# Batch 0's query stack built on TensorE, a second K-parts buffer, and projections placed between the first maxima

**Profiler page.** The page is one execution under the profiler, slowest core; times in us unless marked ns, Lnnn a source line. Parts: engine busy times, 40 slices in busy tenths (PEclk is TensorE's granted clock), DMA queues, the critical chain, the costliest instruction groups (busy, mean ns, idle before and its releaser), DMA issues.

```text
span 314.0 us, 6422 instructions
## 1 busy us (share of the span) xinstructions
PE 236.7 (75%) x2262; PEld 184.5 (59%) x2262; DVE 196.3 (63%) x548; ACT 142.7 (45%) x326; POOL 135.5 (43%) x147
## 2 busy tenths in 40 slices
PE   0198423778998989999697974985618999999960
PEld 0187222456877877777476653653416888888740
DVE  4859400928575777767954676278853555565586
ACT  1245502156675758494443744453304555554310
POOL 8971504105056564756306049002047477774200
PEclk9999985959999999999879895869557999999996
DMA  6905997989999695939569421030003222330153
GB/s 151 243 25 164 144 176 150 218 162 188 253 152 250 109 256 99 261 61 249 89 105 175 142 73 49 9 115 13 0 21 99 64 95 80 84 104 7 31 181 104
DMA packets 41063, 38.86 MB, mean 124 GB/s; under 512 B 4363, under 2 KB 37143, under 8 KB 41032
## 3 DMA queue, kind: packets, MB, share of 16 engines
q1 hardware_dynamic: 39112, 34.19, 51.8%
q0 software_dynamic: 1920, 4.27, 4.8%
HBM read 29.50 MB, written 9.92 MB: 126 GB/s over the span
## 4 chain that ended last, share of the span: by engine, by line
PE 54%; DVE 23%; DMA 10%; issue 3%; SPq 3%; ACT 3%; POOL 2%; POOLq 0%; ACTq 0%; DVEq 0%
PE bank L1233 12%; PE bank L931 5%; PE bank L956 5%; DVE negm L1364 5%; PE bank L902 5%; PE bank L948 5%; PE bank L920 4%; DMA k_parts<-kp 4%; PE bank L1256 4%; PE bank L979 3%; DMA x_all<-in_x_dram 3%; PE bank L939 2%; DMA cx<-in_ctx_dram 2%; PE bank L1260 2%; PE bank L1243 2%
## 5 line engine op out<-in xcount | busy, mean ns | idle before, releaser
L1364 DVE TENSOR_REDUCE negm<-bank 100x1 f32<-100x361 f32 x128 | 63.1, 527 | 47.4 <-PE bank L931 47.1
L739 ACT ACTIVATE probs<-bank 128x400 f32<-128x400 f32 x96 | 45.7, 509 | 25.1 <-PE bank L948 24.1
L931 PE MATMUL bank<-kst,qst 115*100 115x361 bf16 x128 | 38.3, 346 | 4.5 <-DVE negm L1364 3.4
L623 POOL TENSOR_TENSOR kr<-kf,kp 128x361 f32<-128x361 f32 x16 | 13.9, 870 | 61.4 <-ACT kp L715 61.4
L948 PE MATMUL bank<-qst,kst 115*128 115x100 bf16 x384 | 33.8, 220 | 3.1 <-ACT qst L731 2.8
L1233 PE MATMUL bank<-w_experts,xTb 128*128 x120 | 32.4, 407 | 0.4 <-issue 0.4
L948 PEld LDWEIGHTS bank<-qst,kst 115*128 115x128 bf16 x384 | 24.8, 104 | 12.2 <-ACT qst L731 4.4
L920 PE MATMUL bank<-wkv_part,ct_part 128*128 128x256 f32 x144 | 23.5, 308 | 10.9 <-ACT kp L715 10.0
L664 POOL DMA_INDIRECT xg<-xn_rows,row_in x20 | 21.6, 1078 | 22.4 <-DVE row_in L1584 16.6
L1591 DVE TENSOR_TENSOR hid<-bank,sil 128x256 f32<-128x256 f32 (+1 forms) x28 | 11.9, 424 | 24.6 <-ACT sil L779 24.5
L902 PE MATMUL bank<-ct_part,wkv_part 128*128 128x362 f32 x96 | 20.9, 368 | 8.4 <-DVE ct_part L1359 4.3
(11 more groups left out here) (180 smaller groups left out, 473.8 us busy)
## 6 DMA issues: line engine op xcount, KB each, us to landing
kst<-k_parts SPq DMA_DIRECT2D x32, 270.8 KB, 5.4
w_experts_raw<-in_L_ffn_w_dram SPq DMA_DIRECT2D x24, 256.0 KB, 5.0
k_parts<-kp SPq DMA_DIRECT2D x16, 270.8 KB, 6.1
qst<-q_parts SPq DMA_DIRECT2D x14, 200.0 KB, 6.8
cx<-in_ctx_dram SPq DMA_DIRECT2D x8, 256.0 KB, 6.7
yb<-expert_rows SPq DMA_DIRECT2D x8, 200.0 KB
kst<-k_parts SPq DMA_DIRECT2D x16, 90.2 KB, 6.2
q_parts<-qp SPq DMA_DIRECT2D x4, 300.0 KB, 4.7
```

Of the source, the lines that this page charges most:

```text
L623: gp.tensor_tensor(kr[:, m, :], kf[:, m, :], kp[:, m, 0, :], ALU.subtract).then_inc(s_gp, 1)
L739: act.activation(probs[g % 2][:, c, :], s_bank[c][:, 0:GQ], ACT.Exp, scale=SCALE).then_inc(s_exp, 1)
L931: pe.matmul(bank[banks[h]][0:SQ, 0:SK], queries(b, 0, ROWS, h), kst[b.odd][0:ROWS, h, 0:SK], start=True, stop=True).then_inc(s_m_mm, 1)
L1364: ve.tensor_reduce(negm[:, h:h + 1, 0], bank[banks[h]][0:SQ, 0:SK], AX_X, ALU.max, negate=True).then_inc(s_m_rd, 1)
```

**Starting point.**

| | before |
|---|---|
| median of 3 runs | 316.71 us (313.64 to 316.73) |
| profiled execution | 315.78 us, span in the trace 314.0 us |
| PE busy | 236.7 us (75%) |
| DVE busy | 196.3 us (63%) |
| ACT busy | 142.7 us (45%) |
| POOL busy | 135.5 us (43%) |
| chain that ended last | PE 54%, DVE 23%, DMA 10% |

**Task.**

```python
def _L0_xattn_ref(x1, x2, Wq, bq, Wk, bk, Wv, bv, Wo, bo):
    Q = split_heads(x1 @ Wq + bq, SQ)     # x1: layernorm(x), 8 x 100 x 256
    K = split_heads(x2 @ Wk + bk, SK)     # x2: ctx_1024, 8 x 361 x 256
    V = split_heads(x2 @ Wv + bv, SK)
    scores = jnp.einsum('bhqd,bhkd->bhqk', Q, K) / jnp.sqrt(jnp.asarray(HEAD_DIM, Q.dtype))
    attn = jax.nn.softmax(scores, axis=-1)
    ctx = jnp.einsum('bhqk,bhkd->bhqd', attn, V)
    ctx = ctx.transpose(0, 2, 1, 3).reshape(B, SQ, D_MODEL)
    return ctx @ Wo + bo

x = x + _L0_xattn_ref(_layernorm(x), ctx_1024, ...)
x = x + _L0_ffn_ref(_layernorm(x), ...)
```

**Change tried.** For batch 0 a 0/1 matrix `select` picks each head's parts out of `qp` by matmuls and ScalarE puts the result into `qst`; only batches 1 to 3 of the first half still go through DRAM. K of batch 1 gets a parts buffer of its own. SyncE's order changes: the load of batch 3's context stands ahead of the stores of batch 2's K, and the store and stack of the second half of the queries follow the K stacks of iteration 0. The second query half, V of batch 1 and K of batch 2 are projected between the maxima of batch 0, which use two banks in place of four. The load of x is split in two, and the zeros of the first stack's shift rows are written by VectorE.

```diff
@@ -141,6 +141,8 @@
         middle = wb_at + 3 * ONE
         qst = [place(middle, "qst0", [ROWS, H, HALF], BF16)]
+        select = place(middle + 2 * H * HALF, "select", [P, PARTS, HM, ROWS + 1], BF16)
+        kp_ahead = place(middle + 2 * H * HALF + 2 * PARTS * HM * (ROWS + 1), "kp_ahead", [P, KC, PARTS, SK], BF16)
         cx = [place(middle + 2 * ONE + i * 4 * TC * D, f"cx{i}", [P, TC, D]) for i in range(2)]
...
@@ -431,6 +438,15 @@
             return qst[b.n // HB][first:last, heads, cols]
+        def kp_of(b):
+            return kp_ahead if b.n == 1 else kp
+
+        def kp_free(b):
+            return 16 * (b.n - (b.n in (1, 2)))
+
+        def shift_bank(b, m):
+            return first_mt_bank if b.n == 0 and m == 0 else mt_bank[m]
+
         def weight_parts(e):
...
@@ -471,11 +487,12 @@
                              qp[:, :, m, cols]).then_inc(d_q[half], 16)
             def stack_q_parts(half):
-                cols = slice(half * HALF, (half + 1) * HALF)
+                built = 0 if half else SQ
+                cols = slice(half * HALF + built, (half + 1) * HALF)
                 sp.wait_ge(d_q[half], 16 * KC)
                 for part, copies, first in RUNS:
                     for k in range(copies):
-                        sp.dma_start(qst[half][first + k:first + copies * HD:copies, :, :],
+                        sp.dma_start(qst[half][first + k:first + copies * HD:copies, :, built:HALF],
                                      q_dram[part, :, cols].rearrange("(h d) t -> d h t", d=HD)).then_inc(d_qst[half], 16)
@@ -503,7 +520,8 @@
                 sp.dma_start(xn_dram[first * SQ:last * SQ, :].rearrange("(b q) d -> q b d", q=SQ),
                              xn[:, first:last, :]).then_inc(d_xn, 16)
-            sp.dma_start(x_all[:, :, :], x.rearrange("b q d -> q b d")).then_inc(d_x, 16)
+            for first, last in ((0, 96), (96, SQ)):
+                sp.dma_start(x_all[first:last, :, :], x[:, first:last, :].rearrange("b q d -> q b d")).then_inc(d_x, 16)
             sp.wait_ge(s_const, 2)
@@ -520,25 +538,21 @@
             sp.wait_ge(s_kones, 6)
             store_k(at(0), 0)
+            store_k(at(0), 1)
+            stack_k(at(0), 0)
             store_q(0, 0)
-            store_k(at(0), 1)
+            store_k(at(1), 0)
             store_q(0, 1)
-            stack_k(at(0), 0)
+            stack_k(at(0), 1)
+            store_k(at(1), 1)
             stack_q_parts(0)
-            stack_k(at(0), 1)
-            store_k(at(1), 0)
-            store_k(at(1), 1)
             stack_k(at(1), 0)
             stack_k(at(1), 1)
+            load_ctx(at(3))
             store_k(at(2), 0)
             store_k(at(2), 1)
-            for m in range(KC):
-                store_q(1, m)
-            load_ctx(at(3))
             def iteration(i, weights):
-                if i.n == 0:
-                    stack_q_parts(1)
                 if i.n + 4 < B:
@@ -547,6 +561,10 @@
                 load_weights(weights)
                 stack_k(i.plus(2), 1)
+                if i.n == 0:
+                    for m in range(KC):
+                        store_q(1, m)
+                    stack_q_parts(1)
             for n, e in enumerate((E, 0, 1, 2, 3, 4)):
@@ -588,9 +606,8 @@
                 gp.memset(kst[i][ONES:ROWS, :, 0:SK - 1].bitcast(F32), pair_of_ones).then_inc(s_kones, 1)
             gp.wait_ge(s_kones, 6)
-            for q in qst:
-                gp.memset(q[ONES:ONES + PARTS, :, :].bitcast(F32), 0.0).then_inc(s_noshift, 1)
-            gp.wait_ge(s_noshift, 2)
+            gp.memset(qst[1][ONES:ONES + PARTS, :, :].bitcast(F32), 0.0).then_inc(s_noshift, 1)
+            gp.wait_ge(s_noshift, 1)
             def rstd_of(round_, batches):
...
@@ -703,16 +720,16 @@
                 for m in range(KC):
                     act.wait_ge(s_q_mm, KC * half + m + 1)
-                    act.activation(qf[:, m, cols], q_bank[half][m][:, 0:HALF], ACT.Identity, bias=bq_col[:, m:m + 1])
-                    act.activation(qp[:, 0, m, cols], q_bank[half][m][:, 0:HALF], ACT.Identity,
+                    act.activation(qf[:, m, cols], q_bank[m][:, 0:HALF], ACT.Identity, bias=bq_col[:, m:m + 1])
+                    act.activation(qp[:, 0, m, cols], q_bank[m][:, 0:HALF], ACT.Identity,
                                    bias=bq_col[:, m:m + 1]).then_inc(s_qf, 1)
             def evacuate_k(b, m):
                 wait_count(act, s_kp, KC * (b.n - 1) + m + 1)
-                wait_count(act, d_k[m], 16 * b.n)
+                wait_count(act, d_k[m], kp_free(b))
                 act.wait_ge(s_k_mm, KC * b.n + m + 1)
                 act.activation(kf[:, m, :], g_bank[m][:, 0:SK], ACT.Identity, bias=bk_col[:, m:m + 1])
-                act.activation(kp[:, m, 0, :], g_bank[m][:, 0:SK], ACT.Identity,
+                act.activation(kp_of(b)[:, m, 0, :], g_bank[m][:, 0:SK], ACT.Identity,
                                bias=bk_col[:, m:m + 1]).then_inc(s_k_ev, 1)
...
@@ -797,6 +814,12 @@
                     wait_count(act, s_y, u - 1)
                     act.activation(yc[u % 2][:, :], y_bank[u % 2][:, D:2 * D], ACT.Copy).then_inc(s_yc, 1)
+
+            def first_stack(n):
+                act.wait_ge(s_sel_mm, n + 1)
+                act.activation(qst[0][0:ROWS, n * HG:(n + 1) * HG, 0:SQ],
+                               bank[sel_banks[n]][0:ROWS, 0:GQ].rearrange("s (h q) -> s h q", h=HG),
+                               ACT.Copy).then_inc(s_sel_ev, 1)
             ctx_hi(at(0))
@@ -806,17 +829,22 @@
             xn_transposed(0)
             evacuate_k(at(0), 1)
+            ctx_hi(at(1))
             query(0)
+            for m in range(KC):
+                evacuate_k(at(1), m)
             act.wait_ge(s_gp, 3)
             evacuate_v(at(0))
-            ctx_hi(at(1))
-            for m in range(KC):
-                evacuate_k(at(1), m)
+            act.wait_ge(s_noshift_first, 1)
+            for n in range(G):
+                first_stack(n)
+            ctx_hi(at(2))
             xn_transposed(1)
             query(1)
-            ctx_hi(at(2))
+            evacuate_v(at(1))
             for m in range(KC):
                 evacuate_k(at(2), m)
+
             def iteration(i, project=True, maxima=True, before=True):
...
@@ -908,11 +937,16 @@
                 for t in chunks:
                     if t == 0:
-                        pe.wait_ge(s_k_ev, KC * min(b.n + 2, B) if b.n else KC)
-                        if not (isinstance(b.pair, int) and b.n < 2):
+                        if b.n == 1:
+                            pe.wait_ge(s_v_ev, 1)
+                        else:
+                            pe.wait_ge(s_k_ev, KC * min(b.n + 2, B))
+                        if b.n > 1:
                             pe.wait_ge(s_o_ev, b.n - ahead + O0)
-                    if t == TC - 1 and b.n > 0:
-                        pe.wait_ge(s_mt_ev, KC * (b.n + 1 - ahead) + 1 if b.n > 1 else 1)
+                    if t == TC - 1 and b.n == 1:
+                        pe.wait_ge(s_v_ev, 2)
+                    if t == TC - 1 and b.n > 1:
+                        pe.wait_ge(s_mt_ev, KC * (b.n + 1 - ahead) + 1)
                     dst = g_bank[0][:, t * D:(t + 1) * D] if t < TC - 1 else g_bank[1][:, 0:D]
...
@@ -991,50 +1025,67 @@
                                           ident[0:SQ, 0:SQ])
                     mm.then_inc(s_xt_mm, 1)
-            def query(half):
-                pe.wait_ge(d_wq, 16)
-                pe.wait_ge(s_xt, KC * (half + 1))
-                for m in range(KC):
-                    for c in range(KC):
-                        mm = pe.matmul(q_bank[half][m][:, 0:HALF], wq_sb[:, c, m * P:(m + 1) * P],
-                                       xnT[:, c, half * HALF:(half + 1) * HALF], start=(c == 0), stop=(c == KC - 1))
-                    mm.then_inc(s_q_mm, 1)
+            def query(half, m):
+                if m == 0:
+                    pe.wait_ge(d_wq, 16)
+                    pe.wait_ge(s_xt, KC * (half + 1))
+                for c in range(KC):
+                    mm = pe.matmul(q_bank[m][:, 0:HALF], wq_sb[:, c, m * P:(m + 1) * P],
+                                   xnT[:, c, half * HALF:(half + 1) * HALF], start=(c == 0), stop=(c == KC - 1))
+                mm.then_inc(s_q_mm, 1)
+
+            def select_heads(n):
+                m = n // 2
+                pe.wait_ge(s_qp, m + 1)
+                if sel_banks[n] in sel_banks[:n]:
+                    pe.wait_ge(s_sel_ev, sel_banks.index(sel_banks[n]) + 1)
+                for j in range(HG):
+                    for part in range(PARTS):
+                        mm = pe.matmul(bank[sel_banks[n]][0:ROWS, j * SQ:(j + 1) * SQ], select[:, part, n * HG % HM + j, 0:ROWS],
+                                       qp[:, part, m, 0:SQ], start=(part == 0), stop=(part == PARTS - 1))
+                mm.then_inc(s_sel_mm, 1)
             ctx_transposes(at(0))
             pe.wait_ge(s_wkv_lo, 1)
             project_k(at(0), 0)
```

(114 more changed lines are left out.)

**Outcome.** Change in run time: -0.76%.

The kernel after the change takes 314.11 us against 315.34 us before (medians of 20 runs each). The ratio, 0.9924 with an interval of 0.9899 to 0.995, is taken from fast runs alone (14 of the 20 after), which makes it 2.4 us of 315.3 where the medians of all runs differ by 1.2 us. The profiled execution took 312.25 us, with a span of 310.5 us.

What follows compares the result with a forecast made beforehand. The prediction took the prologue to be bound by DMA, not by an engine. Minus 9 us for the earlier iteration 0 plus 2 us given back made 309.7 us, with 304 to 315.5 in eight of ten cases.

Steps and rivals of the forecast that it cites:

- The prologue: Before iteration 0: about 1.5 MB less ahead of batch 3's context load, some 9 us; iteration 0 starts near 56 us.
- The give-back: Iterations 0 and 1: deferred K store and second half of the queries meet slack in an iteration; 2 us counted as lost.
- 5.5 us of transfers: Iterations 0 and 1: 1.1 MB deferred, ahead of batch 3's K stack and batch 5's context, at 207 GB/s.
- The rival: End of iteration 0: second query stack delays loads in iterations 1 and 2 by 10 us or more; 319 us; slower by over 1% 0.09.

**Why the prediction was right on the prologue and wrong on what is given back.**

The prediction was 309.7 us, 2.2% faster; measured were a ratio of 0.9924 and 314.11 us. Its sum was 9 us won by iteration 0 starting earlier, 2 us given back.

**The prologue: right, and larger than said.** The prediction had the prologue bound by the transfers ahead of batch 3's context load and let iteration 0 (one iteration for each batch) start near 56 us. It started at 53.08 us instead of 64.95, still right behind a 3.3 us wait for that context: 11.9 us for the 9 forecast. TensorE's busy time between 40 and 50 us rose from 2.24 to 9.73 us, and the 11.58 us store that K of batch 2 waited for left the chain. Up to that start the trace moved 160 GB/s for 64.95 us before and 172 GB/s for 53.08 us after, some 10.4 and 9.1 MB. By these numbers I estimate that 8 of the 11.9 us are bytes that no longer stand ahead, and 4 us the higher rate, which the prediction took as fixed.

**The give-back: wrong, and the step that failed.** The prediction said that the deferred bytes meet slack in an iteration, "so I count 2 us as lost". Measured were 9.7 us between the starts of iterations 0 and 3: the lead shrank from 11.9 to 2.2 us. That is the main cause of the small result, and most of it is the second query stack: the seven loads that stack the queries of batches 4 to 7, and the wait in front of them, which the change moves into iteration 1. With that stack removed from the changed kernel, iterations 1 and 2 took 36.7 us in place of 42.8, so 6.1 us came back, and the ratio went from 0.9924 to 0.9706.

**Why 2 us was too little.** The 5.5 us of transfers in the term were 1.1 MB, two stores of K's parts and two of query parts. The stack's seven loads, 1.4 MB, were not in it, though the change moves them too: the kernel before issued them at 64.02 us, as its iteration 0 began, and that iteration took 16.5 us; the changed kernel issues them at 79.11 us, in iteration 1. The term also left out that the stack follows a wait: SyncE, which issues these transfers in program order, stood 4.9 us for the stores to land while the context of batch 5 and both K stacks of batch 3 lay behind it. In iterations 1 and 2, with the loads made to wait for nothing, 3.1 us came back; with the wait kept and the bytes cut to a sixteenth, 1.7 us; with both, 6.1 us. So the bytes alone keep about half of that loss and the wait alone over two thirds: the wait bunches the K stores, weights and K stacks behind it, and the bytes fill the DMAs that must carry them. The seven issues cost nothing by themselves. K stacks issued between 84 and 100 us took 10.2 us to land in place of 5.4 us. Moving the same loads earlier, or in two portions later, only moved the wait for a K stack to another iteration: 23.6 us for iteration 1, or 20.7 us for iteration 2, where the kernel before takes 16.8 us. Neither of these two orders found a free place for the 1.4 MB in the first three iterations; that no order has one is not shown.

**A term that was missing.** The change also puts VectorE's cut of the second half's queries between iterations 0 and 1, and the sum had nothing for it. It delays the low part of batch 4's context, and TensorE waits 1.5 us for that in iteration 1. In the changed kernel the granted clock stays at 1.00 from 74 to 79 us, right behind this wait, so there it costs about its own length. In the kernel without the stack the same wait goes with a clock of 0.66 in that stretch, and iteration 1 takes 19.9 us for 16.8, 3.1 us too long. With the stack's loads spread over iterations 1 and 2, moving the cut ahead of iteration 0 took iteration 1 from 19.8 to 16.8 us, so there the cut was all of it; but iteration 0 then took 19.3 us, and the time was not won. As the clock differs, what one removal brings back is not the cost of that part in the changed kernel. There the 9.7 us are 0.5 us in iteration 0, 1.5 us of waiting behind the cut, and, by my estimate from that difference, 7.7 us that come with the stack.

**The rival.** The strongest way to slower was that the second query stack, issued as one block, holds up what stands behind it by 10 us or more. It was the right mechanism with the wrong size: 6 to 8 us, against a gain of 11.9 us. The sum should have given it a place, not a sentence.

**Part of the loss is clock.** TensorE was busy 0.62 us of 4 between 88 and 92 us and was granted 0.65 and 0.50 of full speed in the next two stretches of 4 us: of its two levels of 2.4 and 1.2 GHz, mostly the lower and then only the lower. The Trainium skill's page "TensorE: Matmul & The Clock Gate", section "Part 1: The HAM clock gate (the "warmup" mystery)", has the clock fall to the lower level after idling; the trace agrees, with these 0.65 and 0.50 after the idle stretch. A wait can thus cost more than its own length: in iterations 1 and 2 the trace lists waits of TensorE of 3.4 us for a context, 2.2 us for K stacks and 1.5 us for the context's low part, 7.1 us in all, while the two iterations lost 9.2 us. That the clock is the whole of the difference was not tried. The waits of the changed kernel, 70 to 113 us (us in total, times, longest):

```profile
PE bank L918 <- DMA cx<-in_ctx_dram: 3.4, 1, 3.4
PE bank L965 <- DMA kst<-k_parts: 2.2, 2, 1.2
PE bank L965 <- DVE ct_part L1411: 1.5, 1, 1.5
```

**What to carry to other kernels.**

When a transfer is moved out of a prologue, follow it to its new place: list what stands behind it on the same issuing engine, when each of those must land, and how full the DMAs are there. A wait in front of the moved transfer is worth as much attention as its bytes, since all later issues of that engine stand behind it. Here an earlier start of the loop was worth only what the loads of its first iterations could keep up with.

**What the runs showed of the hardware.**

The issue of a K stack's three loads took 4.96 us at 90.63 us in the changed kernel, behind the query stack's 1.4 MB, and 1.36 us at 91.89 us in the kernel whose stack carries a sixteenth of the bytes with as many issues: the issuing engine itself is held when enough bytes are queued ahead. With the stack moved early it took up to 5.32 us (at 68.97 us). The DMA share alone does not tell: it was 1.15 from 72 to 76 us in the kernel before, and the issue at 73.38 us took 1.35 us. The Trainium skill's page "DMA: Bandwidth & Descriptors", section "Queues, rings and completion order", says that each DMA engine takes the descriptors of its ring in order; the trace agrees in so far as a K stack behind other transfers took 10.2 us to land for 5.4 us.
